# Routing of the next blocks as single vector steps, one per tile, and the layer norm's parts over the first 23 tiles

## The diff under test

Each of the 24 routing steps becomes one call, `route_step(dve, R, b, k)`, which waits for the step before it and issues one instruction (steps 18 and 19 four). In the three halves, the first block's steps go one per tile at t = 28 to 51 and the second block's at t = 55 to 78. The parts of the layer norm go from t = 1 to 13 to t = 1 to 23, the transposes of the weights from t = 24 and 34 to t = 53 and 80, the splits of the attention weights from about t = 17 to 34 to t = 58 to 74. For this the ten rounds before the last are all unrolled in these halves. The store of the routing weights comes after the last expert chunk's load. In the second FFN, steps 1 to 10 go ahead of the layer norm's diagonal, and steps 11 to 24 all after the splits of the first hidden layer.

```diff
@@ -451,71 +451,75 @@
             v = of_groups(tile, lo, n)
             return v[:, :, 0:n // 2], v[:, :, n // 2:n]
 
-        def route_step(dve, R, b, k, ins):
-
-            ins.then_inc(R["route"], 1)
-            dve.wait_ge(*R("route", ROUTE_STEPS * b + k))
-
-        def route_pairs(dve, R, b):
-
-            dve.wait_ge(*R("scores", b + 1))
-            bias = rows[:, R_GB:R_GB + E].unsqueeze(1).broadcast_to([P, 4, E])
-            route_step(dve, R, b, 1, dve.tensor_tensor(r_c[:, :, :], r_s[:, b, :, :], bias, ALU.add))
-            if b:
...
+        def route_find(dve, b, k):
+
+            one = [v.unsqueeze(2) for v in r_k]
+            total = r_k[3][:, 0:4]
+            if k == 1:
+                bias = rows[:, R_GB:R_GB + E].unsqueeze(1).broadcast_to([P, 4, E])
+                return dve.tensor_tensor(r_c[:, :, :], r_s[:, b, :, :], bias, ALU.add)
...
+                    found = dve.max(r_k[2][:, t * 8:t * 8 + 8], r_c[:, t, :])
+                return found
+            if k == 19:
+                for t in range(4):
+                    found = dve.match_replace(r_t3[:, t, :], r_k[2][:, t * 8:t * 8 + 8], r_c[:, t, :], GONE)
...
+                return dve.reciprocal(total, total)
+            return dve.scalar_tensor_tensor(r_t3, r_u3, 2.5, total.unsqueeze(2).broadcast_to([P, 4, E]), ALU.mult, ALU.mult)
+
+        def route_step(dve, R, b, k):
+
+            if k == 1:
+                dve.wait_ge(*R("scores", b + 1))
+            if k == 2 and b:
                 dve.wait_ge(*R("rw_t", b))
-            lo, hi = r_c8[:, :, 0:4], r_c8[:, :, 4:8]
...
-            route_step(dve, R, b, 24, dve.scalar_tensor_tensor(r_t3, r_u3, 2.5, total.unsqueeze(2).broadcast_to([P, 4, E]), ALU.mult, ALU.mult))
-
-
-
+            dve.wait_ge(*R("route", ROUTE_STEPS * b + k - 1))
+            route_find(dve, b, k).then_inc(R["route"], 1)
 
         FFN_CUTS = (W_G, W_H1, W_H2, NW)
 
...
@@ -650,6 +654,9 @@
                         one_centre(dve, N, i - 1)
                 if S is F1 and i == 0:
                     last_weights_low(dve)
+                if R and i >= 2:
+                    for k in range(1, 11):
+                        route_step(dve, R, i - 2, k)
                 if i:
                     one_diagonal(dve, N, i - 1)
                     one_normalise(dve, N, i - 1)
@@ -658,12 +665,8 @@
                         dve.wait_ge(*S("gelu", 8 * i + 4 * (layer_ - 1) + o + 1))
                         split(i, layer_, o)
                     if R and i >= 2 and layer_ == 1:
-                        route_pairs(dve, R, i - 2)
-                        route_groups(dve, R, i - 2)
-                        route_mask(dve, R, i - 2)
-                    if R and i >= 2 and layer_ == 2:
-                        route_top(dve, R, i - 2)
-                        route_weights(dve, R, i - 2)
+                        for k in range(11, ROUTE_STEPS + 1):
+                            route_step(dve, R, i - 2, k)
                 dve.wait_ge(*S("out", i + 1))
                 dve.scalar_tensor_tensor(x[:, cut(i)], ps[:, 3, :], w3_half[:, :], x[:, cut(i)], ALU.mult, ALU.add).then_inc(S["x_new"], 1)
 
...
@@ -983,7 +986,6 @@
 
         SHARED, PER, AHEAD, SLOTS = 4, 8, 3, 4
         ROUNDS = CH // SLOTS
-        SIDE = 4
         ORDERED = tuple((j // 2, j % 2) for j in range(PER))
         CLOSING = ((0, 0), (0, 1), (1, 0), (1, 1), (2, 0), (3, 0), (2, 1), (3, 1))
         FREE_BANKS = (2, 3)
@@ -1031,28 +1033,28 @@
 
                 if first is None:
                     return
-                if L and t == 1 and first in L[1]:
+                if t == 1 and first in L[1]:
                     one_mean(pe, L[0], first, 2)
-                if L and t == 2:
+                if t == 2:
                     one_mean(pe, L[0], second, 3)
-                if L and t == 5 and first in L[1]:
+                if t == 6 and first in L[1]:
                     one_var(pe, L[0], first, 2)
-                if L and t == 6:
+                if t == 8:
                     one_var(pe, L[0], second, 3)
-                if L and t == 9 and first in L[1]:
+                if t == 13 and first in L[1]:
                     one_spread(pe, L[0], first, 2)
-                if L and t == 10:
+                if t == 15:
                     one_spread(pe, L[0], second, 3)
-                if t == 14 and first in L[1]:
+                if t == 21 and first in L[1]:
                     pe.wait_ge(*L[0]("normed", first + 1))
                     route_logits(pe, R, L[0], first, 2)
-                if t == 15:
+                if t == 23:
                     pe.wait_ge(*L[0]("normed", second + 1))
                     route_logits(pe, R, L[0], second, 3)
-                if t == 24:
+                if t == 53:
                     pe.wait_ge(*R("scores", first + 1))
                     route_turn(pe, R, first, 2)
-                if t == 34:
+                if t == 80:
                     pe.wait_ge(*R("scores", second + 1))
                     route_turn(pe, R, second, 3)
 
@@ -1074,11 +1076,12 @@
                     if isinstance(i, int):
                         beside(in_round(i, j))
 
-            begun = SIDE if ahead else 0
-            for i in range(begun):
-                round_(i)
-            with pe.Fori(begun, ROUNDS - 1) as i:
-                round_(i)
+            if ahead:
+                for i in range(ROUNDS - 1):
+                    round_(i)
+            else:
+                with pe.Fori(0, ROUNDS - 1) as i:
+                    round_(i)
...
@@ -1139,28 +1142,28 @@
                     return
                 if t == 4 and first in L[1]:
                     one_square(act, L[0], first)
-                if t == 5:
+                if t == 6:
                     one_square(act, L[0], second)
-                if t == 7:
+                if t == 10:
                     if first in L[1]:
                         one_deviation(act, L[0], first, 2)
                     one_deviation(act, L[0], second, 3)
                     load_table(act, ACT.Silu)
-                if t == 12 and first in L[1]:
+                if t == 18 and first in L[1]:
                     one_high(act, L[0], first)
-                if t == 13:
+                if t == 20:
                     one_high(act, L[0], second)
-                if t == 16:
+                if t == 26:
                     if first in L[1]:
                         route_scores(act, R, first, 2)
                     route_scores(act, R, second, 3)
                     load_table(act, ACT.Silu)
-                if t == 26:
+                if t == 55:
                     route_rows(act, R, first, 2)
-                if t == 35:
+                if t == 82:
                     route_rows(act, R, second, 3)
-                if R is R1 and 17 <= t < 17 + ATT_PARTS:
-                    attention_high(act, t - 17)
+                if R is R1 and 58 <= t < 58 + ATT_PARTS:
+                    attention_high(act, t - 58)
 
             gate_up_high(0, 0)
             silu(0, 0, I)
...
@@ -1292,28 +1297,22 @@
                     return
                 if t == 3 and first in L[1]:
                     one_centre(dve, L[0], first, 2)
-                if t == 4:
+                if t == 5:
                     one_centre(dve, L[0], second, 3)
-                if t == 8 and first in L[1]:
+                if t == 12 and first in L[1]:
                     one_diagonal(dve, L[0], first)
-                if t == 9:
+                if t == 14:
                     one_diagonal(dve, L[0], second)
-                if t == 11 and first in L[1]:
+                if t == 16 and first in L[1]:
                     one_normalise(dve, L[0], first, 2)
-                if t == 12:
+                if t == 18:
                     one_normalise(dve, L[0], second, 3)
-                if t in (17, 26):
-                    route_pairs(dve, R, first if t == 17 else second)
-                if t in (18, 27):
-                    route_groups(dve, R, first if t == 18 else second)
-                if t in (20, 29):
-                    route_mask(dve, R, first if t == 20 else second)
-                if t in (21, 31):
-                    route_top(dve, R, first if t == 21 else second)
-                if t in (23, 32):
-                    route_weights(dve, R, first if t == 23 else second)
-                if R is R1 and t in (19, 22, 24, 25, 28, 30, 33, 34):
-                    attention_low(dve, (19, 22, 24, 25, 28, 30, 33, 34).index(t))
+                if 28 <= t < 28 + ROUTE_STEPS:
+                    route_step(dve, R, first, t - 27)
+                if 55 <= t < 55 + ROUTE_STEPS:
+                    route_step(dve, R, second, t - 54)
+                if R is R1 and 60 <= t < 60 + 2 * ATT_PARTS and t % 2 == 0:
+                    attention_low(dve, (t - 60) // 2)
 
             for t in range(SHARED):
                 shared_gate(t)
@@ -1330,11 +1329,12 @@
```

(104 more changed lines are left out.)

## The program it belongs to

```python
logits = x @ gate_w.T                                  # 64 experts, H = 128
scores = jax.nn.sigmoid(logits)
scores_for_choice = scores + gate_bias[None, :]
grp = scores_for_choice.reshape(T, NG, E // NG)        # 8 groups of 8
group_scores = jnp.sum(jax.lax.top_k(grp, 2)[0], axis=-1)
_, gidx = jax.lax.top_k(group_scores, TOPK_GROUP)      # best 4 groups
...
_, topk_idx = jax.lax.top_k(masked, TOP_K)             # best 8 experts
topk_w = jnp.take_along_axis(scores, topk_idx, axis=1)
topk_w = topk_w / (jnp.sum(topk_w, axis=-1, keepdims=True) + 1e-20)
topk_w = topk_w * ROUTED_SCALE                         # 2.5
...
return jax.nn.silu(x @ gw.T) * (x @ uw.T) @ dw.T       # each expert, I = 88
...
routed = jnp.einsum('eth,te->th', expert_out, rw)
```

## Where the time went without the edit

| | before |
|---|---|
| median of 3 runs | 1844.18 us (1843.59 to 1848.32) |
| profiled execution, its own time | 1839.23 us |
| span of the trace | 1837.0 us, 25263 instructions |
| PE busy | 1629.1 us (89%) |
| DVE busy | 1271.7 us (69%) |
| ACT busy | 1018.7 us (55%) |
| POOL busy | 987.9 us (54%) |

### One profiled run, no edit

One profiled execution on the slowest core, in us unless ns is written; L12 is line 12 of the kernel. 1 busy time (PEld: TensorE's weight loads), 2 busy tenths in 40 slices (PEclk: granted clock), 3 DMA queues, 4 the chain that ended last, 5 costly groups with the idle time before them and its releaser, 6 DMA issues.

```text
span 1837.0 us, 25263 instructions
## 1 busy us (share of the span) xinstructions
PE 1629.1 (89%) x6840; PEld 1203.0 (65%) x6840; DVE 1271.7 (69%) x2156; ACT 1018.7 (55%) x2065; POOL 987.9 (54%) x955
## 2 busy tenths in 40 slices
PE   8997477788899887999799888998998879999998
PEld 6775233333477665788689556886886657878887
DVE  5565799999655748766578477665774586656666
ACT  4433644444333355566477555663776546656665
POOL 1101076676300056788343566883344558878887
PEclk9998799999899989999899999997999899999999
DMA  2000000000000064575200245662000446656664
GB/s 99 10 0 1 0 1 1 0 0 0 7 1 1 1 169 117 139 179 135 56 1 1 52 110 131 176 167 64 1 1 27 104 110 172 170 139 174 173 173 111
DMA packets 57659, 136.51 MB, mean 74 GB/s; under 512 B 10251, under 2 KB 33251, under 8 KB 57187
## 3 DMA queue, kind: packets, MB, share of 16 engines
q1 hardware_dynamic: 57571, 135.47, 28.6%
HBM read 133.33 MB, written 2.10 MB: 74 GB/s over the span
## 4 chain that ended last, share of the span: by engine, by line
PE 60%; DVE 8%; ACT 3%; issue 3%; POOL 2%; POOLq 1%; DMA 0%; ACTq 0%; DVEq 0%; SPq 0%
PE ps L226 18%; PE ps L227 16%; PE ps L228 16%; DVE ps L1283 2%; PE ps L1480 2%; PE ps L1465 1%; DVE e_h L1288 1%; PE ps L1466 1%; PE ps L1467 1%; PE ps L766 1%; POOL m_hc L976 1%; POOL e_lo L234 1%; ACT L240 1%; PE ps L367 1%; POOLq L215 1%
## 5 line engine op out<-in xcount | busy, mean ns | idle before, releaser
L234 POOL TENSOR_TENSOR e_lo<-e_h,e_hi 128x512 fp32r<-128x512 f32 (+1 forms) x368 | 476.0, 1293 | 206.3 <-ACT e_hi L231 196.9
L1283 DVE TENSOR_TENSOR ps<-e_s,ps 128x512 f32<-128x512 f32 x352 | 244.9, 696 | 220.0 <-PE ps L228 157.8
L1129 ACT ACTIVATE e_s<-ps 128x512 f32<-128x512 f32 (+1 forms) x368 | 220.0, 598 | 281.0 <-PE ps L228 280.7
L226 PE MATMUL ps<-xn_hi,eh 128*128 128x512 f32 x704 | 292.1, 415 | 58.0 <-DVE ps L1283 39.5
L227 PE MATMUL ps<-xn_lo,eh 128*128 128x512 f32 x704 | 284.1, 404 | 0.0
L228 PE MATMUL ps<-xn_hi,el 128*128 128x512 f32 x704 | 283.0, 402 | 0.0
L1288 DVE TENSOR_TENSOR e_h<-ps,rwb 128x512 f32<-128x512 f32 x352 | 243.2, 691 | 20.6 <-DVE ps L1283 7.0
L231 ACT ACTIVATE e_hi<-e_h 128x512 fp32r<-128x512 f32 (+1 forms) x368 | 229.6, 624 | 45.9 <-DVE e_h L1288 45.9
L976 POOL TENSOR_TENSOR m_hc<-m_h,m_c 128x512 f32<-128x512 f32 x128 | 172.1, 1345 | 125.0 <-DVE m_h L932 121.9
L234 POOL TENSOR_TENSOR el<-e_raw,eh 128x128 fp32r<-128x128 f32 (+1 forms) x352 | 217.3, 617 | 30.3 <-ACT eh L1118 30.3
L226 PEld LDWEIGHTS ps<-xn_hi,eh 128*128 128x128 f32 x704 | 135.1, 192 | 110.6 <-DVE ps L1283 58.3
(11 more groups left out here) (232 smaller groups left out, 3284.6 us busy)
## 6 DMA issues: line engine op xcount, KB each, us to landing
e_raw<-in_experts SPq DMA_DIRECT2D x176, 192.0 KB, 3.9
rwb<-rw_rows SPq DMA_DIRECT2D x64, 352.0 KB
rwb<-rw_rows SPq DMA_DIRECT2D x80, 256.0 KB
rwb<-rw_rows SPq DMA_DIRECT2D x32, 320.0 KB
rwb<-rw_rows SPq DMA_DIRECT2D x48, 192.0 KB
rwb<-rw_rows SPq DMA_DIRECT2D x32, 224.0 KB
rwb<-rw_rows SPq DMA_DIRECT2D x32, 160.0 KB
rwb<-rw_rows SPq DMA_DIRECT2D x80, 64.0 KB
```

What stands on the lines that cost most here:

```text
L226: pe.matmul(out, w_hi, x_hi, start=start, stop=False, skip_group_check=True)
L234: return eng.tensor_tensor(lo, full, hi.bitcast(F32), ALU.subtract)
L1129: act.activation(e_s[0:rows_, buf, :], ps[0:rows_, 4, :], ACT.Silu).then_inc(S["silu"], 1)
L1283: dve.tensor_tensor(ps[:, bank, :], e_s[:, buf, :], ps[:, 5, :], ALU.mult).then_inc(S["gated"], 1)
```

## A guess before measuring

TensorE was taken to set the pace, about 2.1 us a tile, with some 60 us lost beside side work; a third stays, 40 us gained, second FFN loses 2: 1844 - 40 + 2 = 1806 us, 8 in 10 between 1782 and 1826.

## On the chip

The kernel now needs 3.9% less time.

The changed kernel takes 1771.54 us (median of 4 runs, 1768.84 to 1776.36) against 1843.88 us of the kernel before (median of 4); the ratio is 0.9605, with a 95% interval of 0.958 to 0.9631.

A forecast was written before the change was run, and what follows sets the result against it.

The forecast's parts named there:

- Main cause: Mixture halves: side-work bursts make TensorE wait for the up bank, up to 3.0 us; single steps mostly fit DVE's free 0.7 us.
- The steps that issue four instructions: Routing beside tiles: only these exceed DVE's free 0.7 us; TensorE's down and gate of neighbouring tiles cover that.
- the size of the loss, 60 us: Three mixture halves: matmuls short of 173 per 40 us cost 20 us, 21 us, the first half alike; some 60 us.
- A third stays: Mixture halves: a third of the 60 us stays (table loads, GpSimd's low parts, half starts, fp32 side matmuls); 40 us gained.
- Clock: Mixture halves with routing bursts: granted clock falls to 0.87 to 0.96 after the stalls; no time given.
- Second FFN: Second FFN: steps 11 to 24 as one burst ahead of the next splits may lose 2 us.
- Unrolling: Unrolled rounds of the halves: may lose nothing.
- The rival: Spread steps slow GpSimd, which sets the pace over 50 tiles a half; 75 us lost, about 1859 us; chance of slower 0.04.

## Looking back

### Why the prediction was right in its direction and too small in its size

The kernel is 72 us faster mainly because VectorE no longer does five or six routing steps in a row between two expert tiles, which made TensorE wait: with such bursts alone put back it lost 57 or 70 of the 72 us again, depending on their places.

- **Main cause, right.** The prediction said that bursts of VectorE work between the expert tiles stop TensorE at the single PSUM bank of the up matmuls, and that single routing steps fit into the 0.7 us that VectorE has free in a tile of 2.09 us. With the five bursts per block put back alone, over the same 48 tiles, the kernel took 1841.23 us against 1771.54 us with single steps and 1843.88 us before: a burst of 3.6 us held TensorE for 2.58 us. With two steps in every second tile it took 1775.67 us, so what counts is length beyond the free time, not the number of steps or their waits. With the bursts as close together as before it took 1828.27 us, not more, so the density of the side work wasn't the limit, and 57 of the 72 us go back to the bursts at their old distances. The steps that issue four instructions cost nothing, as the prediction said: their tiles took 2.1 us.
- **The step that failed: the size of the loss, 60 us.** (A half of the mixture is 92 expert tiles; three of the four halves carry the side work.) The prediction took the loss from the number of matmuls in windows: 87 short of 173 per 40 us in three windows of the second half of the mixture, 89 short in two of the third, 20 and 21 us, and the first half alike. By the intervals between tiles those windows lost 33 and 28 us. The count took the 52 and 34 logit, variance, spread and transpose matmuls in them for main matmuls; of the main ones 139 and 123 were missing, at 0.231 us each 32 and 28 us. The windows also left out a part of each half's stretch with side work, another 3 and 13 us, and the first half lost 33 us. The three halves lost 110.8 us against the undisturbed fourth, not 60.
- **A third stays: near, but a guess.** 40.1 of 110.8 us stayed, 36%. No row gave the third, so that it came near is partly luck. Where it stayed fits the reasons named: 34.7 of the 40.1 us lie in the first 28 tiles, with the norm, the scores and ScalarE's table loads (in the second half a tile of 4.42 us and one of 4.67 us hold two loads of 1.28 us each). On the true size a third staying gives 74 us gained, close to the 70 us measured in the span.
- **Terms left out.** The parts of the layer norm and the scores, spread over 26 tiles, were no term of the sum; with them alone put back the kernel took 1793.66 us, 22 us more. A part of it is distance: with ScalarE's square root and its copy of the second block's routing weights one tile behind TensorE's matmuls in place of two, all else changed, the kernel took 1783.9 us, 12.4 us more (9 us by the ratios to the kernel before), as ScalarE waits 2.2 to 2.5 us in its queue with the next silu behind it. Some 8 us of that are the square root's. The scores have the same fault: before, ScalarE stood 3.06 us for the logits, and the tile took 7.97 us; it took 7.86 us with norm and scores put back and no routing in it. So the longest stop of before was not a burst's. The shares overlap: 57 to 70 us for the bursts and 22 for the norm and the scores are more than the 72 together. The moved store, the moved attention splits and the new order in the second FFN were undone in no run by themselves.
- **Clock, named but not priced.** The prediction saw a granted clock of 0.87 to 0.96 after the stalls, and gave it no term. The lower of the two levels was granted for about 47 us of the three halves before and is for 7 us now. At the low level matmuls start 0.43 us apart and not 0.23, so these 40 us are worth at most some 18 us, less where the low clock fell on a stall. The Trainium skill, "TensorE: Matmul & The Clock Gate", section "What's actually happening", says that the gate follows how busy TensorE has been and knows two states; the trace agrees, with 2.58 us of standing still ahead of a fall to half.
- **Second FFN, right.** 2 us of loss were allowed; its last update of x came 0.9 us later. **Unrolling, right:** the median tile took 2.09 us in the loop and takes 2.09 us unrolled.
- **The rival, wrong.** It had the spread steps slow GpSimd until it sets the pace, 1859 us. GpSimd was busy 36.5 us of 40 with routing beside, against 35.3 without, and TensorE was busy all 40 us. The steps met GpSimd the other way round, see below.

### What to carry to other kernels

Side work on an engine that feeds the bottleneck has a size limit per slot: the engine's free time in one tile (0.7 us here), plus what the next tile can catch up (0.35 us). Single steps fill VectorE to 36 of 40 us at no cost, while the same steps two to six at a time cost 57 us close together and 70 us spread out, with a fall of the clock behind some of the stalls. Where in-order engines hand side work on, leave as many tiles between the parts as the receiver runs ahead, two here: one tile cost waits of 2.2 to 3.1 us with the next silu behind them; and size a loss from intervals between like events of the main loop, not from counts that mix small and large instructions.

### What the runs showed of the hardware that was not expected

VectorE's small steps stretch while GpSimd works. In the kernel before, a step of 32 columns took 1.20 us, and the one of the same size behind it, with GpSimd idle, 0.19 us (VectorE and GpSimd on one timeline):

```profile
1080.70 1.28 POOL L234 TENSOR_TENSOR e_lo<-e_h,e_hi 128x512 fp32r<-128x512 f32 x1
1080.83 1.20 DVE L482 TENSOR_TENSOR r_small<-r_t 128x32 f32<-128x32 f32 x1
...
1082.48 0.19 DVE L484 TENSOR_TENSOR r_small<-r_small 128x32 f32<-128x32 f32 x1
```

The long one ends with GpSimd's instruction. The tile's second product, which reads PSUM and one SBUF tile, keeps its 0.69 us beside the same GpSimd instructions. In the changed kernel a step of 64 columns takes 0.52 to 0.54 us beside GpSimd, where in a burst of the kernel before, while GpSimd stood idle for 5.72 us, one took 0.22 us (the first two lines):

```profile
1074.28 0.22 DVE L472 TENSOR_TENSOR r_t<-r_t 128x64 f32<-128x64 f32 x1
1078.77 1.28 POOL L234 TENSOR_TENSOR e_lo<-e_h,e_hi 128x512 fp32r<-128x512 f32 x1 [5.72 <-ACT e_hi L231]
...
1082.55 0.54 DVE L466 TENSOR_TENSOR r_u<-r_t 128x64 f32<-128x64 f32 x1
1084.64 0.52 DVE L468 TENSOR_TENSOR r_t<-r_t 128x64 f32<-128x64 f32 x1
```

The Trainium skill, "SBUF — State Buffer", section "Who interferes with whom", says that a VectorE instruction with two SBUF inputs contends with a GpSimd instruction that reads SBUF; the trace agrees, with 1.20 us against 0.19. So most bursts were longer than their steps at rest. This was no reason for the gain: VectorE's busy time is the same before and after.
